# Sorting stage of a graph kernel: the fourth node comparison of each set, made by ScalarE as square and rectifier

**Profile.** The page is one execution under the profiler, slowest core; times in us unless marked ns, Lnnn a source line. Parts: engine busy times, 40 slices in busy tenths (PEclk is TensorE's granted clock), DMA queues, the critical chain, the costliest instruction groups (busy, mean ns, idle before and its releaser), DMA issues. The chain is left out here.

```text
span 4559.1 us, 83919 instructions
## 1 busy us (share of the span) xinstructions
PE 3458.8 (76%) x25402; PEld 3283.7 (72%) x25402; DVE 2885.4 (63%) x6546; ACT 980.0 (21%) x3750; POOL 2782.7 (61%) x2390
## 2 busy tenths in 40 slices
PE   1888888888888888799996666766666666666666
PEld 1888888888888888699995566666666666666665
DVE  3999999999999999677775244344334334434333
ACT  0333333333333333222220011111111111111111
POOL 1566666656565666421115777777777777777775
PEclk9888887888788888799998688788777787888887
DMA  8122222222222222388883333333333333333332
GB/s 289 72 76 78 78 76 75 76 75 76 75 78 76 77 76 75 138 284 285 283 283 123 103 110 106 108 109 106 110 107 106 110 107 107 110 106 106 110 106 82
DMA packets 209635, 539.58 MB, mean 118 GB/s; under 512 B 46204, under 2 KB 99708, under 8 KB 197053
## 3 DMA queue, kind: packets, MB, share of 16 engines
q1 hardware_dynamic: 62063, 254.46, 16.6%
q0 software_dynamic: 91328, 237.87, 16.3%
q10 hardware_dynamic: 56206, 46.80, 3.2%
HBM read 370.48 MB, written 168.47 MB: 118 GB/s over the span
## 5 line engine op out<-in xcount | busy, mean ns | idle before, releaser
L1256 POOL DMA_INDIRECT r_rows<-x_rows,r_index x1664 | 1582.4, 951 | 529.2 <-issue 482.7
L1274 PE MATMUL r_ps_sum<-r_hot,r_rows 128*128 128x128 f32 x3328 | 613.5, 341 | 669.7 <-DMA r_rows<-x_rows,r_index 669.0
L702 POOL DMA_INDIRECT lines<-a_rows,a_target x476 | 684.8, 1439 | 639.6 <-ACT a_rows L844 570.7
L1274 PEld LDWEIGHTS r_ps_sum<-r_hot,r_rows 128*128 128x128 f32 x3328 | 523.5, 240 | 747.2 <-DMA r_rows<-x_rows,r_index 745.3
L1354 DVE TENSOR_TENSOR ut<-ut,r_ps_sum 128x128 f32 x208 | 60.1, 289 | 1124.1 <-PE r_ps_sum L1274 1124.1
L773 PE MATMUL a_ps_rows<-a_window,a_at_hot 128*128 128x128 f32 x3808 | 694.1, 350 | 23.9 <-ACT a_rows L844 22.8
L844 ACT ACTIVATE a_rows<-a_ps_rows,a_weight 128x128 f32<-128x128 f32 x1904 | 531.7, 373 | 772.5 <-PE a_ps_rows L773 770.8
L773 PEld LDWEIGHTS a_ps_rows<-a_window,a_at_hot 128*128 128x128 f32 x3808 | 640.6, 258 | 42.0 <-ACT a_rows L844 37.9
L1271 PE MATMUL r_ps_sum<-r_hot,r_attr 128*128 128x128 f32 x3328 | 596.4, 339 | 22.6 <-DVE r_hot L1338 22.1
L1271 PEld LDWEIGHTS r_ps_sum<-r_hot,r_attr 128*128 128x128 f32 x3328 | 555.2, 252 | 34.6 <-DVE r_hot L1338 22.4
L1077 PE MATMUL b_ps_ax<-b_hot,b_part 128*128 128x128 f32 x3920 | 462.6, 278 | 32.8 <-DVE b_hot L1132 30.9
(11 more groups left out here) (161 smaller groups left out, 3864.9 us busy)
## 6 DMA issues: line engine op xcount, KB each, us to landing
b_part<-lines SPq DMA_DIRECT2D x98, 1320.0 KB, 6.2
r_attr<-edge_attr_dram SPq DMA_DIRECT2D x207, 512.0 KB, 3.5
r_rows<-x_rows,r_index POOLq DMA_INDIRECT x1664, 2.5
lines<-empty_line ACTq DMA_DIRECT2D x6, 4224.0 KB, 32.6
a_window<-x_dram SPq DMA_DIRECT2D x119, 64.0 KB, 1.9
lines<-a_rows,a_target POOLq DMA_INDIRECT x476, 3.0
b_xin<-x_dram ACTq DMA_DIRECT2D x97, 64.0 KB, 3.4
x_rows<-x_sb ACTq DMA_DIRECT2D x97, 64.0 KB
```

The source lines that it names most:

```text
L702: pool.indirect_dma_start(lines, bass.IndirectOffsetOnAxis(target[:, q, g:g + 1], 0), rows[:, q, g, :], None)\
L1256: pool.indirect_dma_start(rows[:, q, t, :], None, x1_rows, bass.IndirectOffsetOnAxis(index[:, q, t:t + 1], 0)).then_inc(rows_gathered[q], 16)
L1274: done = pe.matmul(ps_sum[u][:, 0:WIN], rows[:, 2 * u + h, t, :], hot[:, 2 * u + h, t, :], start=False, stop=h == 1 and t == HALF - 1)
```

**Old kernel.**

| What | Time |
|---|---|
| median of three timed runs | 4569.42 us |
| the profiled execution, its own time | 4560.92 us |
| span of the profiled execution | 4559.1 us |
| PE busy in 120 to 1800 us (sorting) | 1445.37 us of 1680 |
| DVE busy in the same stretch | 1537.25 us of 1680 |
| ACT busy in the same stretch | 587.18 us of 1680 |
| POOL busy in the same stretch | 1039.61 us of 1680 |
| granted TensorE clock in the same stretch | 0.82 of full |

**Computes.**

```python
gathered = edge_vals[:, None] * x[col]
ax = jax.ops.segment_sum(gathered, row, num_segments=N_NODES)
return ax @ W + b
...
x = _layernorm(x + _L0_gnn_ref(x, src, dst, edge_weight, L0_gnn_W, L0_gnn_b), axis=-1)
```

**Modification.** VectorE makes the comparison (number equal to the partition's own) for lists 0 to 2 only. For list 3 ScalarE takes the square of the difference, and then the rectifier of one minus it; for whole numbers that is 1 where they are equal and 0 elsewhere. ScalarE does this after the wait for `fetch` of list 1 and before it copies the rows of list 1. The semaphore of the comparisons counts three per set, and a new one counts the fourth.

```diff
+        minus_node = sb("a_minus_node", [P, 1])
+        apart = sb("a_apart", [P, RUN * P])
...
             def spread(m, u, g):
...
-                pe.wait_ge(at_hot_ready, m * LISTS + (g + 1))
+                if g == 1:
+                    pe.wait_ge(last_hot_ready, m + 1)
+                else:
+                    pe.wait_ge(at_hot_ready, m * (LISTS - 1) + (1, 0, 2, 3)[g])
...
             def fetch(m, q, g, turn):
...
-                pe.wait_ge(at_hot_ready, m * LISTS + (g + 3))
+                if g == LISTS - 1:
+                    pe.wait_ge(last_hot_ready, m + 2)
+                else:
+                    pe.wait_ge(at_hot_ready, m * (LISTS - 1) + (g + 2))
...
         @block.scalar
+            act.sem_inc(last_hot_ready, 1)
+
+            def heat(m):
+                g = LISTS - 1
+                act.wait_ge(at_spread, m * LISTS + (g + 1))
+                act.activation(apart[:], ps_at[g % 2][:], ACT.Square, bias=minus_node[:]).then_inc(apart_ready, 1)
+                act.wait_ge(apart_ready, m + 1)
+                act.wait_ge(rows_summed, m * LISTS + (g + 1))
+                act.activation(at_hot[:, g, :], apart[:], ACT.Relu, bias=kept.ones[:, 0:1], scale=-1.0).then_inc(last_hot_ready, 1)
...
             def keep_rows(m, q):
...
                     act.wait_ge(rows_summed, m * LISTS + (g + 1 + LISTS))
                     if g == 0:
                         act.wait_ge(weight_ready, m + 2)
+                    if g == 1:
+                        heat(m)
...
+            act.wait_ge(made, 11)
+            act.activation(minus_node[:], node_of[:], ACT.Copy, scale=-1.0).then_inc(minus_ready, 1)
+            act.wait_ge(minus_ready, 1)
...
         @block.vector
-            dve.sem_inc(at_hot_ready, 2)
+            dve.sem_inc(at_hot_ready, 1)
...
                 heat(n, 2)
                 if later:
                     parts_of(n + 1)
-                heat(n, 3)
                 if has(n + 2):
                     blocks_of(n + 2)
```

More of the change, by code:

```diff
@@ L598, in sort_edges @@
         at_hot_ready = sem("a_at_hot_ready")
+        minus_ready = sem("a_minus_ready")
+        apart_ready = sem("a_apart_ready")
+        last_hot_ready = sem("a_last_hot_ready")
         rows_summed = sem("a_rows_summed")
```

**Outcome.** About level: a run takes 0.39% more time than it did.

Over 20 runs each the kernel before took 4566.39 us (median) and the kernel after 4585.26 us. The ratio is 1.0039, with a 95% interval of 1.0022 to 1.0055: slower by 0.4%; the medians lie 18.9 us apart. The forecast was 4587 us.

A forecast was written before the change was run, and what follows sets the result against it. It took a set's length as VectorE's whole sequence plus GpSimd's product. A balance of about -0.1 us plus 0.25 us allowance gave +0.15 us in each of 119 sets, 18 us, hence 4587 us, range 4520 to 4690.

The forecast's parts named there:

- holding each other up: In sorting, VectorE's 99x1 addition and GpSimd's product exclude each other; about 2.55 us of the product's 3.69 are work.
- VectorE's sequence for the length of the set: In sorting, a set lasts as long as VectorE's whole sequence plus GpSimd's product.
- the removal for 1.47 us of it: On VectorE, dropping the fourth comparison (0.75 us) and the wait before it (0.72) saves 1.47 us per set.
- the pair 1.5 us: On ScalarE before the copy of list 1, two dependent passes over 512 columns cost about 0.74 us each, 1.5 together.
- would come later by that: Fourth fetch, last copies and ranks come 1.5 us later; GpSimd's product starts near 1002.1 and ends 0.35 us later.
- The balance: Net change per set over all engines: +0.15 us in each of 119 sets, 18 us slower; chance of slower 0.47.
- the allowance of 0.25 us: Added per set for the new path through TensorE at a changing clock and two ScalarE activations with operand biases: 0.25 us.
- a balance of -0.1: Per set before the allowance: product ends 0.35 us later, but the sum over ranks follows at once, not 0.47 after.

**Why the prediction was right.**

The main cause first. The change takes a wait away from TensorE and gives it one of the same size. Its waits for VectorE fell from 1.88 to 0.51 us a set, its wait for ScalarE before the fourth fetch rose from 0.20 to 1.50, and the granted clock stayed at 0.82; so the set stayed at 15.07 us in the profiled runs. The removal and the addition were also measured apart. With VectorE's fourth comparison removed and nothing in its place (the rows of list 3 left out of the sum) the kernel took 4398.41 us, 0.9632 of before. With ScalarE's pair of operations in front of the copies of list 1, as in the change, it is back at 4585.26 us, 1.0039. With the same pair made one step earlier, before ScalarE waits for the fetch of list 1, it took 4405.40 us. So the gain was there, and the pair's place in ScalarE's order used it up.

Point by point:

- The forecast read VectorE and GpSimd as holding each other up, and that was right. In the sets shown the 99x1 addition fell from 2.59 us to 0.15 and GpSimd's product from 3.69 us to 2.69; over 98 sets the product's mean fell from 3.54 to 2.70 us. But they still meet in some sets: in 34 of 98 the next 99x1 addition was stretched instead, to as much as 2.69 us. "SBUF — State Buffer" of the Trainium skill, section "Who interferes with whom", says that a VectorE instruction with two inputs from SBUF contends with a GpSimd instruction that reads SBUF, that the shared ports are an exclusive lock, and that the order of issue decides who is blocked; the rows here agree.
- The forecast took VectorE's sequence for the length of the set, and the removal for 1.47 us of it. That was close: alone it gave 1.41 us in each of 119 sets (168 us), with 0.75 us less of VectorE's busy time and 0.64 less of its waits. TensorE's busy time fell too, from 12.95 to 12.44 us at a clock of 0.84, and how much of the gain is due to that was not separated. With the pair in place VectorE's sequence no longer sets the length: VectorE waits 2.91 us a set.
- The forecast gave the pair 1.5 us, which was close: 0.69 and 0.72 us. That the fourth fetch, the copies and the product would come later by that was right in kind: TensorE's wait there rose by 1.30 us a set, and in 55 of 98 sets VectorE now waits for the product to end.
- The balance was forecast as +0.15 us a set, +18 us in all, and the medians lie 18.9 us apart. So close an agreement is luck. The forecast shifted each set by the same amount, and the sets of the kernel after lie further apart than those of before, with the clock. Counted over 99 sets of each kernel, from the end of one product to the end of the next: before, 57 sets at 0.8 to 0.9 of the full clock took 14.31 us on average and 42 below that 16.06; none reached 0.9. After, 44 sets at 0.9 or more took 13.12 us and 42 below 0.8 took 17.0. Shorter and longer sets cancel.

Three neighbouring sets of the kernel after (such a stretch need not hold exactly one set's matmuls; stretch, length, busy time and instructions of PE, PEld, DVE, ACT and POOL, then the granted clock, DMA share and GB/s):

```profile
1002.17:1018.51 16.34, 15.04 (x98) 14.85 (x97) 11.41 (x25) 6.49 (x23) 7.41 (x6) 0.60 0.19 70
1018.51:1036.99 18.48, 16.73 (x135) 16.54 (x135) 11.10 (x23) 6.97 (x26) 7.62 (x6) 0.73 0.16 62
1036.99:1049.96 12.97, 10.63 (x101) 10.17 (x98) 12.65 (x23) 6.17 (x21) 7.22 (x6) 0.96 0.23 88
```

- The term that nothing was behind is the allowance of 0.25 us for TensorE's changing clock and for operand biases, which turned a balance of -0.1 into +0.15. In the three sets of the kernel after, the one at 0.96 of the full clock took 12.97 us, and those at 0.60 and 0.73 took 16.34 and 18.48. Between the change as it is and the pair made one step earlier, TensorE's busy time for the same matmuls differs by 1.14 us a set. That the total came out near the allowance for this order was not derived.
- What the pair costs is not one number, as the forecast had it. On top of the kernel before, with VectorE's comparison kept, it cost 51 us; on top of the removal 186 us (1.0039 less 0.9632, times 4566). Its first operation alone, with nobody reading it, cost 17 us on top of the removal.
- Part of that cost goes with the clock, and how large a part depends on what one compares with. Against the kernel with the pair made earlier, the kernel after has 0.30 us more of waits in a set (2.01 against 1.71) and 1.14 us more of busy time for the same matmuls, at 0.82 of the full clock against 0.90. Against the removal alone it has 0.82 us more of waits and 0.61 of busy time, at 0.82 against 0.84. With TensorE's order altered so that eight small matmuls ran before the fourth fetch, TensorE even waited longer in all (2.41 us a set) and the kernel was still faster, 4507.48 us, at 0.87.

Why the clock is granted less freely in one of these orders than in another is not settled. The total of TensorE's waits does not decide it: 1.19 us a set went with 0.84, 1.71 with 0.90, 2.01 with 0.82 and 2.41 with 0.87.

The wider spread goes with the clock too: of the timed runs of the kernel after, the seven at 0.825 or more took 4549 to 4592 us and the four at 0.819 or less 4598 to 4614. The 18.9 us between the medians may lie there. No run held the clock fixed, so that the clock makes the time, and not the time the clock, is a reading and not shown.

**What to carry to other kernels.**

Before moving work to an engine with much idle time, look at which wait of that engine the work will stand in front of; ScalarE was busy only about a third of this stage, and still the same two operations cost 186 us at one place in its order and 7 us (4405.40 against 4398.41) one step earlier. Where TensorE's clock changes within a loop, split the length of a round into busy time and waits: busy time times granted clock was constant within about 2% here, so the split shows whether a change went with moved waits or with another clock. Make the same account for the other engines: VectorE's waits, 0.40 and 0.47 us a set with the removal alone and with the pair made earlier, and 2.91 in the kernel after, show where it set the length. Do not judge by one set where sets differ, as they did here from 13 to 20 us. Test removal and addition apart when a change does both and the time hardly moves.

**What the runs showed of the hardware that was not expected.**

TensorE's work in a set is 10.4 to 10.8 us in busy time times granted clock in seven kernels, but the clock granted for it ranged from 0.82 to 0.90, and with it TensorE's busy time from 13.19 to 11.91 us a set, about as wide a range as that of its waits (1.19 to 2.41). The clock does not decide the time alone: the removal alone and the pair made earlier took the same 13.68 us a set, at 0.84 and 0.90. Slices of 0.85 us of the kernel after (stretch, length, PE busy, granted clock, DMA share, GB/s):

```profile
1010.35:1011.20 0.85, 0.85 (x6) 0.50 0.00 0
1011.20:1012.05 0.85, 0.63 (x5) 0.94 0.17 70
1012.05:1012.90 0.85, 0.00 (x0) 1.00 0.64 249
1012.90:1013.75 0.85, 0.62 (x5) 1.00 0.00 0
1013.75:1014.60 0.85, 0.85 (x12) 1.00 0.00 0
1014.60:1015.45 0.85, 0.85 (x7) 0.57 0.00 0
```

The clock rises from its lower level, 1.2 GHz, to the upper one, 2.4 GHz, near the end of TensorE's work, stays there while TensorE does nothing before the fourth fetch, and falls again in the last slice, in the middle of work without a gap. With the pair made earlier, TensorE stood still for about as long before a fourth fetch (1.20 us against 1.30), where the clock had been up before the gap as well, and it was still up for part of the slice from 1015.45 us on:

```profile
1010.35:1011.20 0.85, 0.00 (x0) 1.00 0.00 0
...
1015.45:1016.30 0.85, 0.85 (x9) 0.83 0.00 0
```

"TensorE: Matmul & The Clock Gate" of the Trainium skill, Part 1, says that the low clock is the default and "activity releases the throttle". A fall that follows a gap fits that; but in these kernels the one with the fewest waits, 1.19 us a set, was not the one with the highest clock, so total waiting is not the measure.
